# Cross-attention on one core: the next tile's rows are turned and split ahead of the scores in each step

**Profile.** One profiled execution on the slowest core, in us unless ns is written; L12 is line 12 of the kernel. 1 busy time (PEld: TensorE's weight loads), 2 busy tenths in 40 slices (PEclk: granted clock), 3 DMA queues, 4 the chain that ended last, 5 costly groups with the idle time before them and its releaser, 6 DMA issues. The chain is left out here.

```text
span 1527.8 us, 29224 instructions
## 1 busy us (share of the span) xinstructions
PE 1278.1 (84%) x8841; PEld 970.8 (64%) x8842; DVE 1051.8 (69%) x2033; ACT 820.5 (54%) x1209; POOL 521.8 (34%) x429
## 2 busy tenths in 40 slices
PE   8689999869974939897899997641699999999996
PEld 4456776644431728754567666541589898989895
DVE  5759999775699775655788887565366656665653
ACT  4555555455697877415777786541243434343432
POOL 2066776400000000001677673564033333333333
PEclk9899999979998559958999999555799999999998
DMA  5100000000135761001132322543232223222220
GB/s 212 66 1 1 0 0 0 1 1 0 63 144 190 250 224 53 1 1 45 43 112 82 119 73 88 179 159 131 90 54 46 46 41 52 39 50 44 49 39 10
DMA packets 63790, 106.87 MB, mean 70 GB/s; under 512 B 9777, under 2 KB 50833, under 8 KB 63089
## 3 DMA queue, kind: packets, MB, share of 16 engines
q1 hardware_dynamic: 49424, 89.17, 17.8%
q0 software_dynamic: 14304, 16.93, 6.1%
HBM read 67.89 MB, written 40.01 MB: 71 GB/s over the span
## 5 line engine op out<-in xcount | busy, mean ns | idle before, releaser
L2110 POOL DMA_INDIRECT out<-ex_yo,ex_mt x78 | 133.0, 1705 | 318.4 <-DVE ex_yo L2085 176.4
L2029 ACT ACTIVATE ex_hT<-ex_ps_h,e_b1T,e_unscale 128x256 f32<-128x256 f32 x312 | 150.5, 563 | 114.9 <-PE ex_ps_h L1987 114.9
L1987 PE MATMUL ex_ps_h<-ex_xT_hi,a_arena 128*128 128x256 f16 x1248 | 212.1, 274 | 0.0
L678 PE MATMUL at_ps_s<-a_arena,at_xnT_hi 128*128 (+1 forms) x512 | 161.3, 398 | 33.6 <-issue 23.6
L700 PE MATMUL at_ps_y<-c_VW,at_pT_hi 128*128 (+1 forms) x1024 | 171.2, 273 | 1.3 <-DVE main_x_res L827 1.3
L1987 PE MATMUL ex_ps_h<-ex_xT_lo,a_arena 128*128 128x256 f16 x624 | 170.8, 274 | 0.0
L2000 PE MATMUL ex_ps_y<-e_w_lo,ex_hT_hi 128*128 x624 | 170.2, 273 | 0.0
L2000 PE MATMUL ex_ps_y<-a_arena,ex_hT_lo 128*128 x624 | 170.2, 273 | 0.0
L2000 PE MATMUL ex_ps_y<-a_arena,ex_hT_hi 128*128 x624 | 170.2, 273 | 0.0
L949 POOL TENSOR_TENSOR at_sc<-at_sc,at_ri 128x960 f32<-128x960 f32 (+1 forms) x96 | 131.9, 1388 | 84.4 <-DVE at_ri L822 84.1
L1191 PE MATMUL gm_bank<-f_xq,f_wide 128*128 (+1 forms) x576 | 129.7, 386 | 20.7 <-ACT gm_stg L1229 16.2
(11 more groups left out here) (323 smaller groups left out, 2805.8 us busy)
## 6 DMA issues: line engine op xcount, KB each, us to landing
at_half<-in_L_ffn_W SPq DMA_DIRECT2D x32, 512.0 KB, 4.6
up_scratch<-gm_stg SPq DMA_DIRECT2D x16, 768.0 KB, 3.2
gm_stg<-up_scratch SPq DMA_DIRECT2D x16, 768.0 KB, 4.3
ex_row<-xs SPq DMA_DIRECT2D x39, 260.0 KB, 2.7
rt_stage<-in_L_ffn_W SPq DMA_DIRECT2D x16, 512.0 KB
main_x_res<-in_x SPq DMA_DIRECT2D x8, 512.0 KB, 11.9
out<-main_x_res SPq DMA_DIRECT2D x8, 512.0 KB, 4.2
xs<-rt_pad SPq DMA_DIRECT2D x18, 130.0 KB
```

Of the source, the lines that this page charges most:

```text
L678: last = nc.tensor.matmul(ps_s[j][:, c * CH:(c + 1) * CH], a[:, d, :], b[:, d, bass.ds(off + c * CH, CH)], start=(n == 0), stop=(n == 3 * ...
L1987: last = nc.tensor.matmul(ps_h[:, n, :], a[:, bass.ds(e * WN + d * HID + n * P, P)], b[:, d, :], start=(m == 0), stop=(m == 3 * DT - 1))
L2029: last = nc.scalar.activation(hT[:, n, :], ps_h[:, n, :], ACT.Relu, bias=b1T[:, bass.ds(e * HT + n, 1)], scale=unscale[:, 0, bass.ds(e, 1)])
L2110: nc.gpsimd.indirect_dma_start(out=acc[:, :], out_offset=bass.IndirectOffsetOnAxis(ap=mt[j][:, q, 1:2].bitcast(U32), axis=0), in_=yo[j][:, ...
```

**Timings so far.**

| What | Before |
|---|---|
| median of 3 runs | 1528.57 us (1528.03 to 1544.82) |
| the profiled execution's own time | 1529.6 us |
| its span in the trace | 1527.8 us |
| TensorE busy over the span | 1278.1 us (84%) |
| VectorE, ScalarE, GpSimd busy over the span | 1051.8, 820.5, 521.8 us |
| 200 to 240 us (first attention): TensorE, VectorE, ScalarE, GpSimd busy | 38.97, 37.43, 23.57, 28.91 us; granted clock 1.00 |
| 780 to 820 us (second attention): the same | 37.32, 32.91, 31.86, 26.44 us; granted clock 1.00 |
| idle time of TensorE's transposes of x in 740 to 940 us, ended by ScalarE's xn | 4.4 us |
| idle time ahead of the scores' matmuls in 740 to 940 us | 4.1 us |

**Reference program.**

```python
q = query @ w_q                      # query = layernorm(x), 1024 x 256 per batch
k, v = jnp.split(context @ w_kv, 2, axis=-1)
scores = jnp.einsum('bhqd,bhkd->bhqk', q, k) * SCALE
attn = jax.nn.softmax(scores, axis=-1)
out = jnp.einsum('bhqk,bhkd->bhqd', attn, v)
x = x + out.reshape(B, NQ, INNER) @ w_out + b_out
```

**Modification.** In TensorE's step the turning of the rows of tile k+4 comes ahead of the scores of tile k+3. In ScalarE's step the high part of those turned rows comes ahead of the copy of the scores. In VectorE's step their low part comes first.

```diff
@@ TensorE, step(k, j)
-                if there(k + 3, NT):
-                    scores(k + 3, (j + 3) % 2)
                 if experts_w and j == 3 and there(k, NT):
                     column_sums(k // NS)
                 if there(k + 4, NT):
                     turn_x(k + 4, j % 2)
+                if there(k + 3, NT):
+                    scores(k + 3, (j + 3) % 2)
                 if there(k, NT):
                     turn_probs(k, j)
@@ ScalarE, step(k, j)
                 if there(k + 4, NT):
                     norm(k + 4, j % 2)
+                if there(k + 4, NT):
+                    high_x(k + 4, j % 2)
                 if there(k + 3, NT):
                     take_scores(k + 3, (j + 3) % NS)
-                if there(k + 4, NT):
-                    high_x(k + 4, j % 2)
                 if there(k, NT):
                     high_p(k, j % 2)
@@ VectorE, step(k, j)
+                if there(k + 4, NT):
+                    rest_x(k + 4, j % 2)
                 if there(k - 2, NT):
                     residual(k - 2)
...
                     total(k // NS)
-                if there(k + 4, NT):
-                    rest_x(k + 4, j % 2)
                 if experts_w and j == 3 and there(k, NT):
                     scale_a(k // NS)
```

**Predicted.** The prediction took TensorE to bound the kernel where the change acts. It summed 1528.6 us before, +7 for the first attention and +62 for the second to about 1598 us, range 1574 to 1622.

**Effect.** Run time went up by 4.9%.

| What | Before | After |
|---|---|---|
| median | 1528.30 us (10 runs, 1522.84 to 1544.82) | 1604.33 us (10 runs, 1602.06 to 1606.83) |
| ratio to before | | 1.0486, 95% interval 1.0452 to 1.0519 |
| profiled execution's own time, its span | 1529.6, 1527.8 us | 1604.62, 1602.9 us |
| first attention, first to last copy of scores (32 copies) | 73.58 to 279.66: 206.1 us | 74.57 to 284.41: 209.8 us |
| second attention, the same | 714.45 to 924.06: 209.6 us | 719.15 to 998.98: 279.8 us |

A forecast was written before the change was run, and what follows sets the result against it.

The forecast's parts named there:

- The bound: Where the change acts, TensorE limits the kernel: busy 37 to 39 of 40 us, steps 6.30 us apart.
- the mechanism: TensorE at its step's head waits for ScalarE's normalised rows, behind scores' copy, high part, exponentials and, in second attention, expert weights.
- The other side: Normalised rows ready in time, only removed waits count: about 1513 us; chances 0.06 within 2%, 0.02 over 2% faster.
- First attention: forecast +7 us: First attention: steps of 6.7 us against 6.30, 0.4 times 32 or 13 us, less the waits removed.
- The period: First attention: head transposes about 0.3 us, scores to copy 2.87, ScalarE's stretch to normalisation's end 3.5; in all 6.7 us.
- what the change took away: Rare waits of the scores for the turned rows' low part, some 5 to 10 us over each attention.
- the base: Step time before the change: 6.30 us in the first attention; 25.9 us for four tiles in the second.
- Second attention: forecast +62 us: Second attention: four tiles at 34.2 us against 25.9; eight such groups give +66 us, less a few at the ends.
- the step that was put at 10.0 us: Second attention: the step that scales the expert weights, with a ScalarE stretch of about 7.1 us, less 0.27 plus 3.17.
- the ends of the attention: Second attention: a few us off the +66 us of eight groups, leaving +62.

**Why the prediction was right, and which term was mis-sized.**

**The bound and the mechanism held.** The prediction said that TensorE bounds both attentions, and that turning the rows at the head of its step makes it wait for ScalarE's normalised rows, which come at the end of ScalarE's step: a loop that the scores had hidden until then. That is the main cause of the 76 us. TensorE's idle time ahead of the turning, ended by those rows, is 95.4 us in the changed kernel and was 16.4 before, and with the rows normalised one tile further ahead, and the three moves kept, the kernel took 1504.3 us against 1528.7 us before and 1604.3 us with the change. With TensorE's move alone it took 1618.6 us, so the moves on the two other engines aren't the cause.

**The other side.** The prediction named about 1513 us for the case that the normalised rows were ready in time. The kernel that makes them ready took 1504.3 us: that way exists, but not without moving the normalisation too. It gains more than the some 15 us that the prediction counted for the waits of the scores that the change removes (5 to 10 us in each attention): TensorE's idle time ahead of the scores was 33.6 us before and is 0.1 us here. About 11 us of the gain lie in the first four steps of the second attention; behind them that attention took as long as before (182.3 and 182.7 us).

**First attention: forecast +7 us, measured +3.7** (209.8 less 206.1 us from first to last copy). The period, the time from one step to the next, was forecast at 6.7 us and is 6.73 in one step (copies at 210.52 and 217.25) and 6.77 in the mean of 31. Mis-sized was what the change took away: before, the 31 steps averaged 6.65 us, some 11 us in all above 31 times the 6.30 us of the one step that was taken as the base, where about 6 us had been taken off.

**Second attention: forecast +62 us, measured +70.2.** Here the size of the period is the step that failed. The prediction put four steps at 34.2 us, worked out from rows in which TensorE has its full clock. Measured were 37.2 to 38.0 us (copies at 818.17, 855.32, 893.28, 930.43, 968.39). The waits that it forecast let the clock fall to 1.2 GHz, and the scores that follow are on the path: behind the wait of 3.74 us ScalarE gets them 4.13 us after the high part instead of 2.29, and the step that was put at 10.0 us takes 12.08. With matmuls of no use in these waits the clock stayed at 1.00, four steps took 34.5 us, close to the forecast's 34.2, and the kernel 1579.3 us. The Trainium skill, "TensorE: Matmul & The Clock Gate", section "HAM oscillation — how this bites in real kernels", describes bursts of matmuls that each start at the lower level because of the wait before them, there a wait for DMA; the trace agrees for a wait on another engine, 3.74 us here. The base was mis-sized as well: 25.9 us for four steps before, where 27.3 were measured (copies at 802.13 and 829.42). Eight groups at the measured 37.6 and 27.3 us make 82 us, of which the ends of the attention took 12 off, not 4: its first four steps grew only from 26.9 to 30.1 us. These errors hid some of the first; that the sum, 1598 us, came out only 6 us short is in part luck.

**What of ScalarE's work counts.** With the normalisation ahead of the expert weights, so that the loop stays but the weights lie outside it, the kernel took 1536.3 us. So the weights inside the loop cost 68 us, of which 20 to 25 us go with the clock (1604.3 less 1579.3 us with the waits filled, and 20.5 us within the second attention). The bare loop leaves the kernel 8 us above the one before, but 32 us above the one with the normalisation moved out of the loop (1504.3 us). In the longest step ScalarE's stretch also holds a wait of its own, 1.17 us for VectorE's scale of the weights; it was not tested alone.

**What to carry to other kernels.**

Before an operation is moved to the head of an engine's step, follow its input back: if its producer stands at the end of another engine's step, and that step waits for what the moved operation now precedes, the two engines take turns and everything in between is on the path. Move the producer a tile ahead together with the consumer. And where a change makes TensorE wait within each step, size the matmuls behind the wait at the lower clock level as well as at the full one.

**What the runs showed of the hardware that was not expected.**

The clock fell in one wait and not in another of the same length. In the changed kernel TensorE waits 2.27 us in the step in which ScalarE makes two squares of expert weights. In some groups of four the scores behind it ran at the lower level, in others at the full one, as two places of TensorE's timeline show:

```profile
831.56 0.44 PE L666 MATMUL at_ps_xT<-main_ident,at_xn 128*128 128x128 f32 x2 [2.27 <-ACT at_xn L724]
831.84 0.60 PE L678 MATMUL at_ps_s<-a_arena,at_xnT_hi 128*128 x2
832.27 0.38 PE L678 MATMUL at_ps_s<-a_arena,at_xnT_lo 128*128 x1
...
868.72 0.69 PE L666 MATMUL at_ps_xT<-main_ident,at_xn 128*128 128x128 f32 x2 [2.27 <-ACT at_xn L724]
869.20 1.06 PE L678 MATMUL at_ps_s<-a_arena,at_xnT_hi 128*128 x2
870.06 0.64 PE L678 MATMUL at_ps_s<-a_arena,at_xnT_lo 128*128 x1
```

Two matmuls took 0.43 us in the first place (832.27 less 831.84) and 0.86 in the second (870.06 less 869.20). The first step took 8.79 us (copies at 825.92 and 834.71), the second 10.38 (863.08 and 873.46). Why the clock fell in the one and not in the other stays open. Filling the waits with 66 matmuls of 224 columns for four tiles was enough to hold the clock at 1.00, and gave back 25 us though the loop stayed closed.
